# A graph network's two hops with bf16 one-hot picks, single-width scalar work and GpSimd waits after every eight gathers

## The diff under test

In the hops, the transposed one-hot matrices are no longer made by TensorE and ScalarE. A new phase writes each edge's lane and relation number, in edge order, to two rows in DRAM; in a hop SyncE broadcasts a stretch of 2048 numbers of such a row to the partitions, and VectorE compares it in place with the partition's number, in bf16. The node table and the relation table are split into three bf16 parts: the heads are picked by three bf16 matmuls each, accumulated in PSUM, and the relations by one bf16 matmul over 96 rows. `hot` has one buffer instead of two and is made during two of the waits for ScalarE; `rhot` has one too, and is made ahead of the tails. The short operations run once over 32 columns. The message is built in place in the head, tail and relation buffers. In the hops and in layers two and three GpSimd waits, after every eighth gather, for the landing of all gathers of the block so far. The program's DMA scratch is set to 8192. The node state `x` is stored to DRAM ahead of the hops and loaded after them.

```diff
+T_PICK = T_S + 1
+AHEAD = 8
...
@@ -927,6 +929,8 @@
                     for j in range(BT):
                         pool.indirect_dma_start(xg[u][:, j, :], None, table[:, :],
                                                 bass.IndirectOffsetOnAxis(ap=idx[u][:, j:j + 1], axis=0)).then_inc(gathered[u], 16)
+                        if j % 8 == 7:
+                            hold(pool, turn, gathered[u], it * (16 * BT) + 16 * (j + 1))
 
...
@@ -1093,6 +1097,8 @@
                     for j in range(BT):
                         pool.indirect_dma_start(xg[u][:, j, :], None, table[:, :],
                                                 bass.IndirectOffsetOnAxis(ap=idx[u][:, j:j + 1], axis=0)).then_inc(gathered[u], 16)
+                        if j % 8 == 7:
+                            hold(pool, turn, gathered[u], it * (16 * BT) + 16 * (j + 1))
...
 
 
...
-        W, Q = 2 * BT, BT // 2
...
+        p_rows = [ps(f"p_rows_{k}", [P, n, P], BF16) for k in "lr"]
+        stored = sem("rw_stored")
...
+        @block.tensor
+        def _(pe):
+            for k, name in enumerate(("lane_b", "rel_b")):
+                for c in range(n):
+                    ins = pe.transpose(p_rows[k][:, c, :], g[name][:, c * P:(c + 1) * P], g["ident_b"][:, :])
+                ins.then_inc(turned, 1)
+
+        @block.vector
+        def _(dve):
+            ch = Chain(dve, chain_s)
+            m = 3 * NREL3
+            ch.step(dve.tensor_scalar(wrap[:, 0:1], g["lane"][0:m, 0:1], float(NREL3), -float(NREL3), ALU.is_ge, ALU.mult))
+            ch.step(dve.tensor_scalar(wrap[:, 1:2], g["lane"][0:m, 0:1], 2.0 * NREL3, -float(NREL3), ALU.is_ge, ALU.mult))
+            ch.sync()
+            ch.do(dve.tensor_tensor(wrap[:, 0:1], wrap[:, 0:1], wrap[:, 1:2], ALU.add))
+            ch.do(dve.tensor_tensor(lane_rel[:, :], wrap[:, 0:1], g["lane"][0:m, 0:1], ALU.add))
+            ch.do(dve.tensor_copy(rel_parts[0:NREL3, :], rel_tab[:, :]))
+            ch.do(dve.tensor_tensor(rest[:, :], rel_tab[:, :], rel_parts[0:NREL3, :], ALU.subtract))
+            ch.do(dve.tensor_copy(part[0][:, :], rest[:, :]))
+            ch.do(dve.tensor_tensor(part[1][:, :], rest[:, :], part[0][:, :], ALU.subtract))
+            dve.sem_inc(split, 1)
+            for k in range(2):
+                dve.wait_ge(turned, k + 1)
+                ch.do(dve.tensor_copy(stage[k][:, :, :], p_rows[k][:, :, :]))
+                dve.sem_inc(staged, 1)
+
+        @block.sync
+        def _(sp):
+            store_nodes(sp, x_kept, g["x"], D, stored)
+            sp.wait_ge(split, 1)
+            for k in range(2):
+                sp.dma_start(rel_parts[(k + 1) * NREL3:(k + 2) * NREL3, :], part[k][:, :]).then_inc(stored, 16)
+            for k, rows in enumerate((rows_l, rows_r)):
+                sp.wait_ge(staged, k + 1)
+                sp.dma_start(rows.rearrange("o (c p e) -> (o p) c e", p=P, e=P), stage[k][:, :, :]).then_inc(stored, 16)
+            sp.wait_ge(stored, 96)
+
...
+def hop_phase(nc, g, parts, rel_parts, lane_rel, rows_l, rows_r, table, acc, tag):
...
+        W, Q, H = 2 * BT, BT // 2, BT // 4
         NW = NT // W
+        SPAN = BT * P
         idx = [sb(f"h_idx{q}" + tag, [P, W], U32) for q in range(2)]
-        hot = [sb(f"h_hot{q}" + tag, [P, W, P]) for q in range(2)]
-        rhot = [sb(f"h_rhot{q}" + tag, [P, W, NREL3], BF16) for q in range(2)]
+        hot = sb("h_hot" + tag, [P, W, P])
+        rhot = sb("h_rhot" + tag, [P, W, NREL3], BF16)
         tg = [sb(f"tail{q}" + tag, [P, W, TW]) for q in range(2)]
-        hg = [sb(f"head{q}" + tag, [P, W, T_USED]) for q in range(2)]
+        hg = [sb(f"head{q}" + tag, [P, W, T_PICK]) for q in range(2)]
         rg = [sb(f"rel{q}" + tag, [P, W, D + 2]) for q in range(2)]
         tr = [sb(f"t_dot_r{q}" + tag, [P, W]) for q in range(2)]
-        hot_t = [sb(f"hot_t{k}" + tag, [P, 4, P]) for k in range(2)]
-        rhot_t = [sb(f"rhot_t{k}" + tag, [NREL3, 4, P]) for k in range(2)]
-        v1, v2 = sb("v1" + tag, [P, W, D]), sb("v2" + tag, [P, BT, D])
+        hot_t = [sb(f"hot_t{h}" + tag, [P, BT, P], BF16) for h in range(2)]
+        rhot_t = [sb(f"rhot_t{h}" + tag, [3 * NREL3, BT, P], BF16) for h in range(2)]
+        v2 = sb("v2" + tag, [P, BT, D])
         sc = sb("sc" + tag, [P, 38, W])
-        p_turn = [ps(f"h_turn{k}" + tag, [P, 4, P]) for k in range(2)]
-        p_rturn = ps("h_rturn" + tag, [NREL3, 4, P], BF16)
         p_head = [ps(f"h_head{k}" + tag, [P, 4, P]) for k in range(2)]
-        p_rel = ps("h_rel" + tag, [P, 4, P])
+        p_rel = [ps(f"h_rel{k}" + tag, [P, 4, P]) for k in range(2)]
         p_sum = ps("h_sum" + tag, [P, 2 * BG, D])
+        p_row = ps("h_row" + tag, [P, 512])
...
+        @block.sync
+        def _(sp):
+            with sp.Fori(0, NW) as b:
+                for h in range(2):
+                    hold(sp, turn, picked, (b * 2 + h) * H + (AHEAD - H))
+                    at = bass.ds((b * 2 + h) * SPAN, SPAN)
+                    sp.dma_start(hot_t[h][:, :, :].rearrange("p t e -> p (t e)"),
+                                 rows_l[:, at].broadcast_to([P, SPAN])).then_inc(rows_in[h], 16)
+                    sp.dma_start(rhot_t[h][:, :, :].rearrange("p t e -> p (t e)"),
+                                 rows_r[:, at].broadcast_to([3 * NREL3, SPAN])).then_inc(rows_in[h], 16)
 
         @block.gpsimd
         def _(pool):
@@ -1342,52 +1419,43 @@
                     for j in range(W):
                         pool.indirect_dma_start(tg[q][:, j, :], None, table[:, :],
                                                 bass.IndirectOffsetOnAxis(ap=idx[q][:, j:j + 1], axis=0)).then_inc(gathered[q], 16)
+                        if j % 8 == 7:
+                            hold(pool, turn, gathered[q], it * (16 * W) + 16 * (j + 1))
...
         def _(pe):
-            def turn_quad(b, q, k):
-                hold(pe, turn, kept, b * Q + (k + 1))
-                for j in range(4):
-                    pe.transpose(p_turn[k % 2][:, j, :], hot[q][:, 4 * k + j, :], g["ident"][:, :])
-                hold(pe, turn, kept, b * Q + (k + 2))
-                for j in range(4):
-                    ins = pe.transpose(p_rturn[:, j, :], rhot[q][:, 4 * k + j, :], g["ident_b"][:, :])
-                ins.then_inc(turned, 1)
-
-            def pick(b, q):
-
-                hold(pe, turn, hot_done, b * 2 + 1)
-                turn_quad(b, q, 0)
-                for k in range(Q):
-                    if k + 1 == Q // 2:
-                        hold(pe, turn, hot_done, b * 2 + 2)
-                    if k < Q - 1:
-                        turn_quad(b, q, k + 1)
-                    hold(pe, turn, kept, b * Q + (k + 1 + SEED))
-                    hold(pe, turn, taken, b * Q + (k + 1))
-                    if k % 2 == 0:
-                        chunk = chunks(pe, g["map"][1], b * (2 * BG // PACK) + k // 2)
-                    for m in range(2):
-                        for j in (2 * m, 2 * m + 1):
-                            pe.matmul(p_head[k % 2][:, j, 0:T_USED], hot_t[k % 2][:, j, :],
-                                      tab[:, bass.ds(chunk[2 * (k % 2) + m], 1), 0:T_USED], start=True, stop=True)
-                    for j in range(4):
-                        ins = pe.matmul(p_rel[:, j, 0:D + 2], rhot_t[k % 2][:, j, :], rel_tab[:, :], start=True, stop=True)
-                    ins.then_inc(picked, 1)
+            def pick(b):
+                for h in range(2):
+                    hold(pe, turn, hot_done, b * 2 + (h + 1))
+                    for i in range(H):
+                        k = h * H + i
+                        hold(pe, turn, taken, b * Q + (k + 1))
+                        if k % 2 == 0:
+                            chunk = chunks(pe, g["map"][1], b * (2 * BG // PACK) + k // 2)
+                        for j in range(4):
+                            for part in range(3):
+                                pe.matmul(p_head[k % 2][:, j, 0:T_PICK], hot_t[h][:, 4 * i + j, :],
+                                          parts[:, bass.ds(chunk[2 * (k % 2) + j // 2], 1), part, :], start=(part == 0), stop=(part == 2))
+                        for j in range(4):
+                            ins = pe.matmul(p_rel[k % 2][:, j, 0:D + 2], rhot_t[h][:, 4 * i + j, :], rel_parts[:, :], start=True, stop=True)
+                        ins.then_inc(picked, 1)
 
             def body(b, q, it, left):
                 if left:
-                    pick(b + 1, 1 - q)
+                    pick(b + 1)
                 hold(pe, turn, added, b + 1)
                 for j in range(W):
                     if j % BT == 0:
+                        hold(pe, turn, edge_hot, b * 2 + (j // BT + 1))
                         hold(pe, turn, relu_done, b * 2 + (j // BT + 1))
-                    ins = pe.matmul(p_sum[:, j // 2, :], hot[q][:, j, :], v1[:, j, :], start=(j % 2 == 0), stop=(j % 2 == 1))
```

(238 more changed lines are left out.)

8 lines of the change are left out of this document (1 added, 7 removed).

## The program it belongs to

```python
head_emb, tail_emb = entity_emb[head], entity_emb[tail]
rel_emb = relation_emb[relation_type]              # 32 relations
ricci = _l2_normalize(tail_emb + rel_emb)
hyper_head = expmap0(head_emb)
hyper_tail = expmap(tail_emb, hyper_head)
hyper_rel = expmap(rel_emb, hyper_head)
res = project(mobius_add(hyper_tail, hyper_rel))
res = logmap(res, hyper_head) + ricci * 1e-07
res = jax.nn.relu(res)
sums = zeros((n_entities, 64)).at[head].add(res)
return sums / clip(counts, 1.0)
```

## Baseline

| what | value |
|---|---|
| time, median of 3 runs | 23039.28 us (23038.02 to 23041.26) |
| profiled execution: its own time, its span | 23051.97 us, 23049.8 us |
| DVE busy over the span | 16340.2 us (71%) |
| PE busy over the span | 13675.9 us (59%) |
| POOL busy over the span | 12994.4 us (56%) |
| ACT busy over the span | 3026.0 us (13%) |
| inside layer two, 10800 to 12150 us (1350 us) | PE 1001.43, DVE 1033.22, POOL 918.35 us; granted clock 0.83 |
| inside the second hop, 19200 to 22800 us (3600 us) | PE 2866.16, DVE 2712.56, ACT 1065.53, POOL 1793.15 us; granted clock 0.50 |

### Its profile

How to read it: one execution, slowest core, us unless ns; L and a number is a source line. 1 busy time by engine, 2 the same in 40 slices (tenths; PEclk the granted TensorE clock), 3 DMA queues, 4 the chain that set the end, 5 groups by cost and what they waited for, 6 DMA issues and landing times. The chain is left out here.

```text
span 23049.8 us, 227800 instructions
## 1 busy us (share of the span) xinstructions
PE 13675.9 (59%) x54195; PEld 9628.1 (42%) x54196; DVE 16340.2 (71%) x35518; ACT 3026.0 (13%) x5332; POOL 12994.4 (56%) x12782
## 2 busy tenths in 40 slices
PE   0033334666666666657777433347777776888886
PEld 0033332222222222223333333346666665777775
DVE  8744447999999999987776222247777776777777
ACT  0011110000000000000000000012222222222322
POOL 0188886666666666647664377734444443444443
PEclk9999996555555555558887555555555555555555
DMA  4033331111111111121112011141111111111112
GB/s 177 20 70 69 69 70 29 24 24 24 25 25 24 24 24 24 24 22 29 27 27 20 14 26 26 26 28 24 24 24 24 24 24 24 24 24 24 24 24 21
DMA packets 1053965, 748.37 MB, mean 32 GB/s; under 512 B 759499, under 2 KB 869579, under 8 KB 1053283
## 3 DMA queue, kind: packets, MB, share of 16 engines
q0 software_dynamic: 419904, 437.84, 11.8%
q1 hardware_dynamic: 633504, 305.73, 5.7%
HBM read 534.01 MB, written 204.86 MB: 32 GB/s over the span
## 5 line engine op out<-in xcount | busy, mean ns | idle before, releaser
L734 PE MATMUL p_rad<-w_stack,hid_t 99*128 99x512 bf16 (+1 forms) x6656 | 3080.3, 620 | 1984.4 <-DVEq L824 1073.9
L1343 POOL DMA_INDIRECT tail<-ball,h_idx x3328 | 3628.1, 1090 | 1010.7 <-issue 982.5
L806 DVE TENSOR_REDUCE red<-prod 128x96 f32<-128x1536 f32 x1664 | 2901.0, 1743 | 3.5
L734 PEld LDWEIGHTS p_rad<-w_stack,hid_t 99*128 99x128 bf16 (+1 forms) x6656 | 772.7, 132 | 3932.4 <-issue 3930.7
L335 POOL DMA_INDIRECT rec_a<-rec,slot x1600 | 1983.2, 1239 | 517.3 <-issue 488.7
L690 POOL DMA_INDIRECT rec_b<-l_rcb x1600 | 1912.1, 1195 | 570.8 <-issue 514.5
L1094 POOL DMA_INDIRECT l_xg<-h_tab,l_idx x1664 | 1570.0, 944 | 996.4 <-issue 506.8
L1373 PE MATMUL h_head<-ball_nodes,hot_t 128*128 x6656 | 1686.7, 432 | 721.0 <-issue 587.6
L942 PE MATMUL l_sum<-outer,l_hot 128*128 128x512 f32 x3328 | 1706.1, 678 | 650.8 <-DVEq L987 650.8
L928 POOL DMA_INDIRECT l_xg<-x_tab,l_idx x1664 | 1570.1, 944 | 818.2 <-issue 502.5
L668 POOL DMA_INDIRECT l_xg<-in_x,l_idx x1664 | 1577.7, 948 | 525.5 <-issue 475.5
(11 more groups left out here) (353 smaller groups left out, 23044.0 us busy)
## 6 DMA issues: line engine op xcount, KB each, us to landing
rec_a<-fill SPq DMA_DIRECT2D x128, 728.0 KB, 19.4
l_rec<-rec_a SPq DMA_DIRECT2D x104, 896.0 KB, 4.8
tail<-ball,h_idx POOLq DMA_INDIRECT x3328
t<-in_type SPq DMA_DIRECT2D x100, 500.0 KB
l_xg<-in_x,l_idx POOLq DMA_INDIRECT x1664, 2.5
l_xg<-x_tab,l_idx POOLq DMA_INDIRECT x1664, 2.4
l_xg<-h_tab,l_idx POOLq DMA_INDIRECT x1664, 2.4
rec_a<-rec,slot POOLq DMA_INDIRECT x1600
```

The source lines that it names most:

```text
L734: ins = pe.matmul(p_rad[j % 2][:, h * 512:(h + 1) * 512], hid_t[j // 4 % 2][0:K3 + 3 * (1 - i), j % 4, i, :], w_stack[i][0:K3 + 3 * (1 - i ...
L806: ch.step(dve.tensor_reduce(red[:, j, :], prod[j % 3][:, :, :], AX, ALU.add))
L1343: pool.indirect_dma_start(tg[q][:, j, :], None, table[:, :], bass.IndirectOffsetOnAxis(ap=idx[q][:, j:j + 1], axis=0)).then_inc(gathered[q ...
```

## Forecast, written ahead of the run

Before, neither VectorE nor TensorE alone set a hop's block; GpSimd's issue bounds layer three. Hops -1560, layer three +416, layer two +200, row building, splitting and copies +90: about -850 us, so 22200 us, range 21650 to 22750.

## Measured

The kernel now needs 2.2% more time.

The kernel became slower: 23556.44 us (23548.39 to 23560.86) against 23040.85 us, a ratio of 1.0223 with a 95% interval of 1.0212 to 1.0234. The time stands in three stages. From the first gather to the last one, layer two went from 2253 to 2592 us (+339), layer three from 2076 to 2581 us (+505), and the two hops together from 7579 to 7287 us (-293). In the two profiled executions, 23049.8 and 23553.0 us long, the rest of the program came out some 50 us shorter; by the medians it is 35 us.

The account below looks back on a forecast made before the run.

Parts of the forecast that it names:

- Layers two and three were to lose 616 us: Gathers of layers two and three: two landings of about 2 us a block, +416 us in layer three, +200 in two.
- where 200 was forecast: Layer two: 22 us a block before, 2 us above GpSimd's pace with landings, so +200 us.
- The hops were to fall to 57 us a block and gain 1560 us: Two hops, 104 blocks: from 72 to 57 us a block, 1560 us less.
- VectorE's sum: Hops: VectorE busy 54 us a block before; after the change it needs 50 to 58 us with its waits.
- was to save 6 to 13 us: Hops, per block: some 72 pairs become single 32-column operations of 190 to 300 ns, 6 to 13 us less.
- TensorE was to be no bound any more: Hops: without float32 picks and transposes TensorE needs some 33 us a block, against 57 us busy before.
- Four bf16 compares were to cost 5 us a block: Hops, VectorE: four new bf16 compares add at most 9 us at the float32 price; 5 us taken.
- The waits in the hops were to bring GpSimd to 53 us a block: Hops: 44 us of gather issue and four landings of about 2 us, more if broadcast rows slow the gathers.
- Building the rows, splitting and copies were to cost 90 us: Row building, splitting and copies around the hops: +90 us by estimate.
- its way to be wrong: Landings of 5 us, not 2: hops 65 us a block (-730), layers two and three +1850, about 24200 us; slower: chance 0.09.

## Looking back

### Why the prediction was wrong

The main cause of the slowdown is that GpSimd waits for the landing of every eighth gather in layers two and three. With that wait as the only change the kernel before took 23776 us, 729 us more; the changed kernel without it took 22767 us, 790 us less than with it and 280 us less than the kernel before. In the trace the wait makes a block of 16 gathers 24.8 us where layer three had 20.0, because nothing else bounds that layer: GpSimd issued without a pause, so each stop of about 2.4 us is added to the time. With the whole change the two layers lost 844 us; the rebuilt hops gained only 293 us, and that does not pay for it.

Point by point:

- **Layers two and three were to lose 616 us; they lost 844.** The mechanism was right, the size was off: a stop for a landing was counted as 2 us. The next gather starts 3.8 us after the eighth instead of 1.25 us, and about 3.6 instead of 1.25 at the block's end, so a stop costs 2.3 to 2.6 us, and 104 blocks make 505 us in layer three. The page before had shown 2.4 us from issue to landing. In layer two a block took 21.7 us and takes 24.9, since GpSimd's own pace (24.8 us) is now the bound there as well: +339 us where 200 was forecast. The Trainium skill's page "DMA: Bandwidth & Descriptors", section "Anatomy of one DMA — SWDGE (gpsimd) path", gives about 2.0 us of fixed cost for a DMA and lays most of it on the wait for the write's receipt. These traces agree in size, with 2.4 us, and show that issuing the next gather hides it, while a wait on the semaphore does not.

- **The hops were to fall to 57 us a block and gain 1560 us; they fell to 69 and gained 293.** This is the step that failed, and it failed in VectorE's sum. First, VectorE's 54 us of busy time a block were taken as what it needs. Its 72 us less the 9.8 us of waits for ScalarE are 62 us: the gaps between instructions that depend on each other, and the loading of chunk numbers, are not busy time, and they were still there when TensorE's load had more than halved. Second, making single operations of 32 columns out of pairs of 16 was to save 6 to 13 us, with a pair at twice the mean of 183 ns. But the two halves of a pair overlap. VectorE's time line before (x2 is a pair), and then after:

```profile
21038.02 0.29 DVE L1589 TENSOR_TENSOR sc<-sc 128x16 f32<-128x16 f32 x2
21038.23 0.29 DVE L1590 TENSOR_TENSOR sc<-sc 128x16 f32<-128x16 f32 x2
21038.44 0.31 DVE L1591 TENSOR_TENSOR sc<-sc 128x32 f32<-128x32 f32 x2
21038.67 0.30 DVE L1592 TENSOR_TENSOR sc<-sc,head 128x16 f32<-128x16 f32 x2
```

```profile
21462.70 0.19 DVE L1649 TENSOR_TENSOR sc<-sc 128x32 f32<-128x32 f32 x1
21462.92 0.23 DVE L1650 TENSOR_TENSOR sc<-sc 128x64 f32<-128x64 f32 x1
21463.19 0.23 DVE L1651 TENSOR_TENSOR sc<-sc 128x64 f32<-128x64 f32 x1
21463.44 0.19 DVE L1652 TENSOR_TENSOR sc<-sc 128x32 f32<-128x32 f32 x1
```

  A pair takes 0.21 to 0.23 us from start to start. The single operation that does the work of both takes 0.22 to 0.27 us, because each now waits for the one right before it. A row of the kernel before had said so: the 204 operations of line 1594, with a mean of 183 ns, had 30.8 us of busy time, which is 151 ns each, and that is only possible if they overlap. With the pairs put back into the changed kernel it took 23339 us, 218 us less. So this part of the rebuilding cost 2 us a block where 6 to 13 were counted as saved. VectorE's 62 us, 2.4 for the single operations, 3.6 for the compares and 1.0 of waits that are left make the 69 us. The Trainium skill's page "VectorE: DVE Perf Modes", section "The DRAIN you can't avoid", says that an operation does not start until the one before has left the pipeline, and adds: "A next op that is not held starts earlier". This trace shows the second case in the pairs, where two operations of 0.17 to 0.19 us end 0.29 to 0.31 us after the first began.

- **TensorE was to be no bound any more: right.** Its busy time in a hop's stretch of 3100 us fell from 2488 to 1117 us. What that brought is the end of the wait for ScalarE, 9.8 to 1.0 us a block. That ScalarE itself answers sooner was shown by taking the one-hot compares out of the waits: the kernel then took 23752 us, 196 us or 1.9 us a block more, and not the 7 us a block that the same two waits took before. Which part of the answer's speed is due to the bf16 picks and which to the missing evictions of transposes was not separated.

- **Four bf16 compares were to cost 5 us a block.** They take 0.79 and 0.74 us each, 3.1 us, and all the one-hot compares together 3.6 us more than before. The broadcast rows doubled the traffic, 24 to 51 GB/s, without a cost that the traces show.

- **The waits in the hops were to bring GpSimd to 53 us a block, close to the bound.** They are hidden: without them the changed kernel took 23538 us, 19 us less, which is no clear difference, and GpSimd only waited longer for VectorE to free a buffer.

- **Building the rows, splitting and copies were to cost 90 us.** From layer three's last gather to the hops' first one it took 236 us before and 251 us in the changed kernel without the waits in the two layers: some 15 us. The stretches between and behind the hops became 9 and 8 us shorter, so the term came out near nothing.

So from start to start on VectorE a block of the second hop changed by -8.4 us (operations ahead of a ScalarE answer, with the wait) + 2.4 (single operations) + 3.6 (compares) - 0.1 (the rest) = -2.5 us, from 71.6 to 69.1; the forecast had -15. The layers' waits alone (+729 us) and all the rest without them (-280 us) sum to +449 where the whole change is +515. Of the 66 us between, 53 lie in the two layers, which lost 791 us with the waits alone and 844 with the whole change. In layer three the eighth gather's rows landed after 2.4 us in both, and GpSimd started the next gather 1.25 us after the landing instead of 0.8. Why it takes longer there is open, and so are the other 13 us.

The forecast named the outcome's cause as its way to be wrong, but at a price of 5 us a landing. At 2.4 us a stop it was enough, since the gain that it had to be set against was a fifth of the one forecast.

### What to carry to other kernels

A wait for a landing costs its full latency on a queue whose issue sets the pace (2.4 us a stop in layer three) and next to nothing on one that waits for buffers anyway (19 us in the two hops), so look for the engine that the stage waits for before a wait is put in. Before halves are merged, compare the pitch from start to start with the mean duration: where busy time over count is under the mean, the operations overlap, and the merged one saves less than it seems or costs more. What an engine needs is its stretch less its waits for others, not its busy time.

### What the runs showed of the hardware

Two independent VectorE operations of 16 or 32 columns, each of 0.17 to 0.19 us, started about 0.12 us apart, so that a pair took no longer than one dependent operation of twice the width. A bf16 compare of 128x2048 with one number per partition took 0.79 us, the float32 compare of two tensors of the same shape 2.29 us. After a wait for a landing GpSimd started its next gather 0.8 to 1.25 us after the landing itself. And a DMA scratch of 8192 instead of the default, without the waits, left layer three's gathers at their pace: 2079 us against 2076.
